# A blockwise VectorE turn of the third layer's output in place of a TensorE transpose, with the work around it reordered

## What was changed

TensorE no longer turns x3. VectorE's transpose turns each 32x32 block of x3 in place on its way from PSUM to SBUF (x3b), and VectorE and ScalarE then move the blocks, eight small copies each for a half of x3, into the blocks of x3t that will later hold other data (x3_raw). The rounding to fp32r and the subtraction then read x3_raw in SBUF, the last subtraction in place. In the back half the q products of the first four slices are all issued ahead of the first signs, and they wait for the first addition of the output before, no longer for all of it; the signs still wait for all. The front work is spread anew over the steps, the second half of yt goes to another PSUM bank, the low-rank weights of the next pair are loaded ahead of its x and split earlier among the steps, and the routing precedes the output additions on VectorE. The split of the columns moves from 256 to 264.

```diff
@@ -50,7 +50,8 @@
     NPV = NEXT + 2 * RL
 
 
-    NV = 256
+    NV = 264
+    BLK = 32
...
@@ -101,7 +102,8 @@
     q_hi, _ = at("q_hi", [P, KT, D], F32R)
 
 
-    x3t, _ = at("x3t", [P, KT, 6, TOK], F32R)
+    x3t, o = at("x3t", [P, KT, 6, TOK], F32R)
+    x3_raw, _ = at("x3_raw", [P, KT, 6, TOK], F32, o)
...
@@ -222,6 +225,12 @@
         def y_half(yh):
             return yt[:, 4 * yh:4 * yh + 4]
 
+        def quadrant(h, i, j):
+
+            src = x3b[BLK * i:BLK * i + BLK, :].rearrange("p (k j c) -> p k j c", k=KT // 2, j=4)[:, :, j, :]
+            at_c = BLK * (i % 2)
+            return x3_raw[BLK * j:BLK * j + BLK, 4 * h:4 * h + 4, 3 * (i // 2), at_c:at_c + BLK], src
+
...
             def iteration(t, prefetch):
                 q = t - 1
                 for s in range(STEPS):
-                    if s == 3 and prefetch:
+                    if s == 4 and prefetch:
                         sp.wait_ge(y_done, 2 * t + 2)
-                        load_x(t + 1)
                         load_g(t + 1)
                         sp.wait_ge(a_lo_ok, t + 1)
-                        sp.wait_ge(x3t_done, 2 * t)
-                        load_a(t + 1)
+                        sp.wait_ge(moved_act, 2 * t)
+                        sp.wait_ge(moved_dve, 2 * t)
+                        load_a(labelers_of(t + 1))
+                        load_x(t + 1)
...
@@ -463,56 +475,54 @@
                 w = cuts[c + 1] - cuts[c]
                 hi(bs[:, cuts[c]:cuts[c + 1]], set_ps[0][c][:, 0:w]).then_inc(p_hi_ok, 1)
 
+            def x3_move(t, h):
+                act.wait_ge(x3b_ok, 2 * t + h + 1)
+                for i in range(4):
+                    for j in range(2, 4):
+                        dst, src = quadrant(h, i, j)
+                        ins = nc.scalar.activation(dst, src, ACT.Copy)
+                ins.then_inc(moved_act, 1)
+
             def x3t_hi(t, h):
-                act.wait_ge(x3t_done, 2 * t + h + 1)
-                hi(x3t[:, 4 * h:4 * h + 4, 1:3, :],
-                   r1[:, :].rearrange("p (k b n) -> p k b n", k=4, b=2)).then_inc(x3t_hi_ok, 1)
-
-            def x3_out(t, h):
-                act.wait_ge(x3_done, 2 * t + h + 1)
-                if h == 0:
-                    nc.scalar.activation(x3n[:, :], c_ps[0][:, :], ACT.Copy).then_inc(x3n_ok, 1)
-                else:
-                    act.wait_ge(x3t_done, 2 * t + 1)
-                    nc.scalar.activation(x3n[:, 0:HALF - PX], c_ps[1][:, 0:HALF - PX], ACT.Copy)
-                    nc.scalar.activation(x3n[:, HALF - PX:HALF], r0[:, 0:PX], ACT.Copy).then_inc(x3n_ok, 1)
+                act.wait_ge(moved_dve, 2 * t + h + 1)
+                act.wait_ge(moved_act, 2 * t + h + 1)
+                hi(x3t[:, 4 * h:4 * h + 4, 1:3, :], x3_raw[:, 4 * h:4 * h + 4, 0:4:3, :]).then_inc(x3t_hi_ok, 1)
 
             def iteration(t, back, prefetch):
                 q = t - 1
                 if back:
                     y_hi(t, 0, r2)
+                    y_hi(t, 1, r1)
+                    x3_move(q, 1)
                     x3t_hi(q, 1)
-                    y_hi(t, 1, r0)
                 for s in range(STEPS):
-                    if s == 15:
-                        x3t_hi(t, 0)
                     if back and s % 2 == 1:
                         to_sign(q if s + AHEAD < STEPS else q + 1, (s + AHEAD) % STEPS)
-                    if s == 6:
+                    if s == 4:
                         act.wait_ge(low_t_done, t + 1)
                         hi(low_t[:, :], r1[:, 0:P]).then_inc(low_hi_ok, 1)
-                    if s == 9:
+                    if prefetch and s == 9:
+                        a_hi(t + 1)
+                    if s == 8:
                         act.wait_ge(route, 11 * t + 2)
                         nc.scalar.activation(ex[:, :], top[:, 0:1], ACT.Exp, scale=-1.0, bias=top[:, 1:2])\
                             .then_inc(ex_ok, 1)
-                    if s == 12:
+                    if s == 10:
                         act.wait_ge(gt_done, t + 1)
                         hi(gt_hi[:, :], r2[:, 0:P]).then_inc(gt_hi_ok, 1)
-                    if s == 13:
-                        if prefetch:
-                            act.wait_ge(a_lo_ok, t + 2)
-                        x3_out(t, 0)
+                    if s == 12:
+                        x3_move(t, 0)
+                    if s == 14:
+                        x3t_hi(t, 0)
                     for k in q_at.get(s, []) if not back else []:
                         q_upper(k)
-                    if prefetch and s == 10:
-                        a_hi(t + 1)
-                x3_out(t, 1)
 
             iteration(0, False, True)
             with act.Fori(1, PAIRS - 1) as t:
                 iteration(t, True, True)
             iteration(PAIRS - 1, True, False)
 
+            x3_move(PAIRS - 1, 1)
             to_sign(PAIRS - 1, 5)
             x3t_hi(PAIRS - 1, 1)
...
@@ -639,12 +650,31 @@
                 rows = bs[RL:2 * RL, cuts[c]:cuts[c + 1]]
                 lo(rows, set_ps[0][c][RL:2 * RL, 0:w], rows).then_inc(p_lo_ok, 1)
 
+            def x3_turn(t, h):
+                dve.wait_ge(x3_done, 2 * t + h + 1)
+                if h == 1 or not (isinstance(t, int) and t == 0):
+                    dve.wait_ge(moved_act, 2 * t + h)
+                    dve.wait_ge(moved_dve, 2 * t + h)
+                if h == 0:
+                    nc.vector.transpose(x3b[:, :], c_ps[0][:, :]).then_inc(x3b_ok, 1)
+                else:
+                    nc.vector.transpose(x3b[:, 0:HALF - PX], c_ps[1][:, 0:HALF - PX])
+                    nc.vector.transpose(x3b[:, HALF - PX:HALF], r0[:, 0:PX]).then_inc(x3b_ok, 1)
+
+            def x3_move(t, h):
+                dve.wait_ge(x3b_ok, 2 * t + h + 1)
+                for i in range(4):
+                    for j in range(2):
+                        dst, src = quadrant(h, i, j)
+                        ins = nc.vector.tensor_copy(dst, src)
+                ins.then_inc(moved_dve, 1)
+
             def x3t_lo(t, h):
                 dve.wait_ge(x3t_hi_ok, 2 * t + h + 1)
                 tiles = slice(4 * h, 4 * h + 4)
-                ps = r1[:, :].rearrange("p (k b n) -> p k b n", k=4, b=2)
-                lo(x3t[:, tiles, 0:4:3, :], ps, x3t[:, tiles, 1:3, :])
-                lo(x3t[:, tiles, 4:6, :], ps, x3t[:, tiles, 1:3, :]).then_inc(x3t_lo_ok, 1)
+                lo(x3t[:, tiles, 4:6, :], x3_raw[:, tiles, 0:4:3, :], x3t[:, tiles, 1:3, :]).then_inc(x3t_copy, 1)
+                dve.wait_ge(x3t_copy, 2 * t + h + 1)
+                lo(x3t[:, tiles, 0:4:3, :], x3_raw[:, tiles, 0:4:3, :], x3t[:, tiles, 1:3, :]).then_inc(x3t_lo_ok, 1)
 
             def pick_low(t):
...
@@ -721,34 +751,38 @@
                 q = t - 1
                 if back:
                     y_lo(t, 0, r2)
-                    y_lo(t, 1, r0)
+                    y_lo(t, 1, r1)
+                    x3_turn(q, 1)
+                    x3_move(q, 1)
                     x3t_lo(q, 1)
                 for s in range(STEPS):
                     if back and s % 2 == 0:
                         to_sign(q if s + AHEAD < STEPS else q + 1, (s + AHEAD) % STEPS)
+                    if s == 1:
+                        pick_low(t)
                     if s == 4:
-                        pick_low(t)
-                    if s == 6:
                         dve.wait_ge(low_hi_ok, t + 1)
                         rows = low_t[2 * RL:3 * RL, :]
                         lo(rows, r1[2 * RL:3 * RL, 0:P], rows).then_inc(low_lo_ok, 1)
-                    if back and s == 7:
-                        finish_half(q, 0, back_ps, out_sb)
-                    if s == 8:
+                    if prefetch and s == 8:
+                        a_lo(t + 1)
+                    if s == 7:
                         route_top(t)
-                    if s == 9:
                         route_gates(t)
-                    if s == 12:
+                        if back:
+                            finish_half(q, 0, back_ps, out_sb)
+                    if s == 10:
                         dve.wait_ge(gt_hi_ok, t + 1)
                         lo(gt_lo[:, :], r2[:, 0:P], gt_hi[:, :]).then_inc(gt_lo_ok, 1)
-                    if prefetch and s == 13:
+                    if prefetch and s == 10:
                         make_g(t + 1)
-                    if s == 15:
+                    if s == 11:
+                        x3_turn(t, 0)
+                        x3_move(t, 0)
+                    if s == 14:
                         x3t_lo(t, 0)
                     for k in q_at.get(s, []) if not back else []:
                         q_lower(k)
-                    if prefetch and s == 10:
-                        a_lo(t + 1)
                 if back:
                     finish_half(q, 1, back_ps, out_sb)
...
@@ -860,6 +896,8 @@
             def v_step(t, k):
 
                 if k == 0:
+                    if not (isinstance(t, int) and t == 0):
+                        pe.wait_ge(x3b_ok, 2 * t)
```

(86 more changed lines are left out.)

## What the kernel has to compute

```python
x = x + L0(x, itok_B_0_2, W, lora_A, lora_B_w)        # base W plus a low-rank term picked per sequence
x = x + einsum('bct,bcd->bdt', x, weights[cond])      # L1: 64x64 mix per sequence
x = x + L2(x, itok_B_0_7, W, Wr, A, B)                # base W plus gated rank-16 experts, top 2 of 8
# L3:
output = einsum('bsi,oi->bso', x, W) + b
diff = einsum('bsi,bio->bso', x, 2 * mask - 1)        # mask: int32, (32, 1024, 1024)
x = x + output + diff * coeff[:, None, None]
```

## Where the time went without the edit

| | |
|---|---|
| median of three runs | 720.61 us (719.96 to 720.81) |
| profiled execution, its own time | 719.44 us |
| its span | 717.6 us |
| PE busy | 711.7 us (99%) |
| PEld busy | 619.6 us (86%) |
| DVE busy | 380.0 us (53%) |
| ACT busy | 250.4 us (35%) |
| TensorE's granted clock | 1.00 |

### Profiler output for the unedited kernel

How to read it: one execution, slowest core, us unless ns; L and a number is a source line. 1 busy time by engine, 2 the same in 40 slices (tenths; PEclk the granted TensorE clock), 3 DMA queues, 4 the chain that set the end, 5 groups by cost and what they waited for, 6 DMA issues and landing times.

```text
span 717.6 us, 11343 instructions
## 1 busy us (share of the span) xinstructions
PE 711.7 (99%) x3702; PEld 619.6 (86%) x3702; DVE 380.0 (53%) x776; ACT 250.4 (35%) x366; POOL 11.5 (2%) x17
## 2 busy tenths in 40 slices
PE   8999999999999999999999999999999999999998
PEld 7999999888888888888888888888888888888887
DVE  5621316756454555555555656555555555556555
ACT  5411215524242424333433334332424242424234
POOL 5100000000000000000000000000000000000000
PEclk9999999999999999999999999999999999999999
DMA  9400247587878878787968787878777778787794
GB/s 332 132 31 29 78 128 249 175 275 250 275 262 265 263 238 291 237 287 226 298 216 300 228 288 246 271 253 267 262 259 255 258 263 271 253 271 253 230 345 180
DMA packets 89517, 170.21 MB, mean 237 GB/s; under 512 B 9762, under 2 KB 14754, under 8 KB 89506
## 3 DMA queue, kind: packets, MB, share of 16 engines
q1 hardware_dynamic: 89218, 169.68, 71.7%
q10 hardware_dynamic: 288, 0.40, 0.2%
HBM read 161.66 MB, written 8.39 MB: 237 GB/s over the span
## 4 chain that ended last, share of the span: by engine, by line
PE 96%; DVE 3%; DMA 0%; ACT 0%; issue 0%; POOL 0%; DVEq 0%; POOLq 0%
PE d_base L926 24%; PE c L891 22%; PE d_m L935 16%; PE r L814 7%; PE r L866 6%; PE c L814 5%; PE r L857 4%; PE c L907 3%; PE d_base L814 2%; PE r L920 2%; PE c L905 1%; DVE q_lo L529 1%; PE c L926 1%; PE r L902 1%; PE r L935 1%; DMA m_raw<-in_w 0%
## 5 line engine op out<-in xcount | busy, mean ns | idle before, releaser
L452 ACT ACTIVATE sign<-mask_in 128x1024 fp32r<-128x1024 int32 x124 | 129.5, 1058 | 226.5 <-DMA mask_in<-in_mask 226.5
L926 PE MATMUL d_base<-q_hi,x3t 128*128 128x512 f32 (+1 forms) x496 | 195.8, 398 | 0.0
L891 PE MATMUL c<-pv_hi,yt 128*128 128x456 f32 (+1 forms) x512 | 182.4, 389 | 0.0
L615 DVE TENSOR_SCALAR sign<-mask_in 128x1024 fp32r<-128x1024 int32 x124 | 84.2, 690 | 127.8 <-DMA mask_in<-in_mask 127.3
L935 PE MATMUL d_m<-sign,x3t 128*128 128x512 f32 x480 | 149.2, 392 | 0.0
L891 PEld LDWEIGHTS c<-pv_hi,yt 128*128 128x128 f32 x512 | 96.2, 188 | 20.5
L926 PEld LDWEIGHTS d_base<-q_hi,x3t 128*128 128x128 f32 x496 | 92.7, 188 | 19.1 <-DVE out_sb L711 3.7
L935 PEld LDWEIGHTS d_m<-sign,x3t 128*128 128x128 f32 x480 | 90.1, 188 | 20.2
L891 PE MATMUL c<-pv_lo,yt 128*128 128x512 f32 (+1 forms) x256 | 97.5, 381 | 0.0
L926 PE MATMUL d_base<-q_lo,x3t 128*128 128x512 f32 (+1 forms) x248 | 96.4, 389 | 0.0
L711 DVE SCALAR_TENSOR_TENSOR out_sb<-d_m,coeff_sb,out_sb 64x512 f32<-64x512 f32 x120 | 90.0, 750 | 5.3
(11 more groups left out here) (127 smaller groups left out, 754.6 us busy)
## 6 DMA issues: line engine op xcount, KB each, us to landing
mask_in<-in_mask SPq DMA_DIRECT2D x248, 512.0 KB, 5.5
x_in<-in_x SPq DMA_DIRECT2D x16, 512.0 KB, 5.7
out_x<-out_sb SPq DMA_DIRECT2D x30, 256.0 KB, 5.4
q_raw<-in_w3t SPq DMA_DIRECT2D x8, 512.0 KB, 5.5
last_mask<-in_mask SPq DMA_DIRECT2D x8, 512.0 KB, 8.7
m_raw<-in_m2ext SPq DMA_DIRECT2D x7, 580.0 KB, 9.4
a_raw<-in_labelers SPq DMA_DIRECT2D x30, 128.0 KB, 2.1
m_raw<-in_w SPq DMA_DIRECT2D x6, 512.0 KB, 3.3
```

Source lines behind the costliest of these rows:

```text
L452: nc.scalar.activation(sign[:, s % RING, :, :], mask_in[:, s % RING, :, :], ACT.Copy, scale=2.0, bias=-1.0).then_inc(sign_odd, 1)
L615: nc.vector.tensor_scalar(sign[:, s % RING, :, :], mask_in[:, s % RING, :, :], 2.0, -1.0, ALU.mult, ALU.add).then_inc(sign_even, 1)
L891: ins = mm(c_ps[h][:, 0:n_cols], yt[:, k, a, :], b[:, k, cols], start=(k == 0 and n == 0), stop=False)
L926: ins = mm(ps, x3t[:, k, a:a + 2, :].rearrange("p b n -> p (b n)"), b[:, k, cols], start=(k == 0 and n == 0), stop=(k == KT - 1 and n == 2))
```

## Expected

TensorE was taken to bound the loop: 720.6 us, less 14.9 for the turns and 2 for earlier q products, plus 4.5 at the ends, gave 708.2; predicted 708 us, range 702 to 717.

## Timing with the edit

Change in run time: -0.74%.

The changed kernel takes 715.13 us (median of four runs, 714.06 to 716.07) beside 720.44 us of the kernel before, whose median is now of four runs too: a ratio of 0.9926, 95% interval 0.9908 to 0.9945. That is faster by 5.3 us, where 12.4 us had been forecast, and inside the range of 702 to 717 us.

The account below looks back on a forecast made before the run.

Parts of the forecast that it names:

- The price of the turns on TensorE: In TensorE's loop stream: the two turns of x3 cost 0.44 and 0.49 us, 0.93 a pair, 14.9 us over 16 pairs.
- the earlier q products: In the loop: q products no longer wait for the whole output addition, an estimated saving of 2 us over the loop.
- The new work stays hidden in the loop: VectorE gains some 6 us a pair and x3 to x3t about 2 us, covered by q products, signs and front work.
- The strongest way to be slower: Turn and copies cost double, VectorE's chain ends 1 us late at step 4 in 15 passes: 723 us; slower 0.13.
- The ends: At the first and last pair the longer chain shows, without another pair's front work: about 1 and 3.5 us, estimates.

## Review

### Why the sign was right and the size was not

The kernel got faster because its loop is bound by TensorE's stream and the turn left that stream: a pass of the loop fell from 37.27 to 36.02 us. How that is shared between the turn and the new order is read from the starts in the traces; no run takes the two apart. The kernel gained 5.3 us where 12.4 were forecast, because at the first and the last pair VectorE's list had x3's turn in a place that made TensorE wait, 5.3 us and 5.0 us, and its clock fell for it: about 14.5 us were lost at these two places, where the forecast had put 4.5. With changes of order and waits at the ends alone the same kernel takes 705.67 us, beside 719.06 of the kernel before on that chip.

**The price of the turns on TensorE: right, a little low.** The forecast read 0.44 and 0.49 us for the two turns of a pair from the starts around them, 0.93 together, and added 2 us over the loop for q products that start before the output addition is done: 1.06 us a pass in all. A pass fell by 1.25. The second turn was undervalued: the two halves of yt around it took from 434.64 to 436.12 to the start of the second, where the eight records of one half need 0.85 now (1.70 for 16), so it cost 0.63, the hole after it included. 0.44 and 0.63 are 1.07; the wait at step 8, where two starts took 0.58 (418.06 to 418.64) in place of some 0.44, gives 0.14 more, as much as the forecast put for the earlier q products. That leaves 0.04 unexplained. With the first pair the loop gave some 2.5 us more than the 16.9 forecast, and by that luck hides as much of the miss at the ends.

**The new work stays hidden in the loop: right.** The forecast expected the early q products, the signs and the front work at step 3 to cover the longer chain from x3 to x3t. The moves of half of x3 were put at 2.3 us and took 1.83 on VectorE and 2.54 on ScalarE beside it; VectorE is busy 211 of 300 us in the loop, 165 before, and TensorE runs without a hole. The second half of x3t was done at 442.70 us, 1.7 us before TensorE wanted it, at the end of 5.0 us of front work of step 3. What the early q products cover is the output addition, and they are worth more there than the 0.13 us a pass that the forecast gave them: with each q product back beside its signs, and behind the whole output addition, TensorE waited 3.3 us a pass for that addition, a pass took 41.4 us, and the kernel 789.93 us. The strongest way to be slower, a chain of doubled cost that is late in every pass, did not come.

**The ends: the step that failed.** The forecast gave 1 us to the first pair and 3.5 to the last, estimates without a row, and for the longer chain alone. At the first pair TensorE stood 5.3 us, for a thing that the forecast did not look at: before the loop it waits for all eight low parts of q. The change put x3's turn and moves, which have to wait for x3, ahead of the last two of these in the lists of VectorE and ScalarE, and the trace shows them done in that order. The two slices ended at 142.2 us where TensorE was free at 137.3. At the last pair the turn stood behind 3.8 us of output additions on VectorE, with no front work of a next pair to run meanwhile, and TensorE waited 1.24 and 3.75 us. With the two slices of q put behind x3 and waited for by halves, the kernel took 710.68 us; with the output additions put behind the last turn, 711.24; with both, 705.67 (719.06 for the kernel before beside them). So the waits came from what stood in line ahead, for the most part. What is left of the longer chain itself, in the kernel with both, is a wait of about 2 us at either end, 3.9 together, near the 4.5 that the forecast had meant.

**The clock, which the forecast left out.** Each long hole cost twice. After the wait at the first pair the granted clock read 0.50, the lower of the two levels (1.2 of 2.4 GHz), from 142.5 to 146.0 us; the yt group took 3.4 us where it takes 1.70, and that pass was 2.4 us longer than the next (1.65 after the same wait in the profiled run of the kernel with only the end changed). At the last pair 0.50 was read from 697 to 700 us, and the four steps from 695.27 to 701.58 took 6.3 us where the kernel before needs 4.6. Where an experiment cut a wait to under 2 us, the clock stayed at 1.00 behind it, in the one execution of each that has a trace. The Trainium skill, in "TensorE: Matmul & The Clock Gate", part 1, describes two such levels and a return to the lower one after idle time; the trace agrees, 0.50 and 1.00.

The sum by these terms: -18.75 for 15 passes at 1.25, -0.67 in the first pair's front half, most of it the turn, +5.4 and +2.4 at the start, +6.7 at the end, +1.5 in the set-up that the change does not touch, +0.1 after: -3.3, and the profiled spans differ by -3.4 us.

The block copies bear on another page: the Trainium skill, in "VectorE: DVE Perf Modes", "The three transpose paths", says that VectorE turns only blocks of 32x32, each for itself. The trace agrees: the blocks of each half of x3 are put in place by 16 moves, 256 on each of the two engines in all. The same page, in the section on its errata, says that operations that read SBUF pay a fixed cost for each instruction; the trace agrees in kind: a copy of 128 columns took ScalarE 0.31 us, eight of them 2.54, and one pass over 512 columns 0.62.

### What to carry to other kernels

Work that leaves the bounding engine of a pipelined loop is gained in every pass, but price the first and the last pass by themselves, in rows: list what each engine has in line ahead of the new work there, and what everyone waits for before the loop begins. Work that has to wait goes into an engine's list behind work that does not. A long hole in TensorE's stream (here 5.3 us, and 1.24 and 3.75 close together) is to be counted with the matmuls at the lower clock that follow it. And a stream made shorter covers less: look for what just ended in time before, as the output addition did here, and give TensorE work ahead of it that doesn't need it.

### What was not expected of the hardware

A wait of 5.3 us in a stream that was otherwise full was followed by matmuls at half the clock that made the pass 2.4 us longer; waits of 1.9 and 2.0 us, at the two ends of the kernel with both new orders, were followed by none. Between them it went either way: with the q products back beside their signs TensorE waited 2.0 to 2.6 us once in each of 15 passes, and the clock read 0.50 after 12 of these waits and stayed at 1.00 after three. ScalarE's copy of 32x128 elements (307 ns) is dearer than VectorE's (217 ns), so of two equal shares of eight ScalarE's sets the end: 2.54 us against 1.83.
